# Softmax row sums in a two-layer attention kernel: the logarithm reads PSUM directly, without a VectorE copy

## What was changed

The two VectorE copies of the sums into SBUF are taken out. ScalarE takes the logarithm straight from row 64 of pb4 and of pb5, in two instructions of 512 elements in place of one of 1024. The ScalarE step no longer waits for a VectorE step of its own, but for the pair's last value product (`op_avl`). The spreading matmul waits for the two evictions and for the ScalarE step, as the reader of pb4 and pb5.

```diff
-                        def f_sums(v):
-                            v.tensor_copy(a32t[0:1, o_sums:o_sums + TC],
-                                          pb4[64:65, :])
-                            v.drain()
-                            return v.tensor_copy(
-                                a32t[0:1, o_sums + TC:o_sums + 2 * TC],
-                                pb5[64:65, :])
-                        op_sums = P.add("V", f_sums,
-                                        deps=[op_avl, pv.get(("rcpd",))],
-                                        name=f"C{L}sums{qc}.{p}")
-
                         def f_rcp(s):
-                            s.activation(a32t[0:1, o_rcf:o_rcf + 2 * TC],
-                                         a32t[0:1, o_sums:o_sums + 2 * TC], AF.Ln)
+                            s.activation(a32t[0:1, o_rcf:o_rcf + TC],
+                                         pb4[64:65, :], AF.Ln)
+                            s.drain()
+                            s.activation(a32t[0:1, o_rcf + TC:o_rcf + 2 * TC],
+                                         pb5[64:65, :], AF.Ln)
                             s.drain()
                             return s.activation(a16t[0:1, o_nrm:o_nrm + 2 * TC],
                                                 a32t[0:1, o_rcf:o_rcf + 2 * TC],
                                                 AF.Exp, scale=-1.0)
-                        op_rcp = P.add("S", f_rcp, deps=[op_sums, pv.get(("bcd",))],
+                        op_rcp = P.add("S", f_rcp, deps=[op_avl, pv.get(("bcd",))],
                                        name=f"C{L}rcp{qc}.{p}")
-                        pv[("rcpd",)] = op_rcp
+                        op_sums = op_rcp
```

## The computation

```python
for layer in (0, 1):
    xn = layernorm(x)
    s = attention(xn)          # softmax(Q K^T / 8) V, then an output projection
    g = silu(ffn(xn))          # layer 0: 16 experts, 4 per token, and a shared one; layer 1: 3072 wide
    x = x + s * g
```

## Baseline

| | before |
|---|---|
| time, median of 2 runs | 5214.2 us (5214.14 to 5214.26) |
| profiled execution: its own time, its span | 5209.66 us, 5208.1 us |
| busy: TensorE matmul, VectorE, ScalarE | 3700.3, 1374.0, 1320.9 us |
| granted TensorE clock, 0 to 2200 us (layer 0, norm and feed-forward) | 0.90 |
| granted TensorE clock, 2400 to 2800 us (layer 0, attention) | 0.81 |
| granted TensorE clock, 3400 to 4350 us (layer 1, norm and feed-forward) | 0.89 |
| granted TensorE clock, 4700 to 4950 us (layer 1, attention) | 0.84 |

### Its profile

The page is one execution under the profiler, slowest core; times in us unless marked ns, Lnnn a source line. Parts: engine busy times, 40 slices in busy tenths (PEclk is TensorE's granted clock), DMA queues, the critical chain, the costliest instruction groups (busy, mean ns, idle before and its releaser), DMA issues.

```text
span 5208.1 us, 44485 instructions; the slowest of 8 cores (5180.0 to 5208.1 us)
## 1 busy us (share of the span) xinstructions
PE 3700.3 (71%) x14712; PEld 1461.1 (28%) x14712; DVE 1374.0 (26%) x2204; ACT 1320.9 (25%) x1509; POOL 281.5 (5%) x522
## 2 busy tenths in 40 slices
PE   2256667899999999766766766626999764566665
PEld 0022223344444444322222222212444221122221
DVE  3432320230231231222222222243111124433322
ACT  1100000110110110045555554411111003444553
POOL 1000000000000000000000000011111000000000
PEclk7588889999999999888888878758999996878887
DMA  2257778444344344300111112144444201111111
GB/s 79 65 164 201 203 190 208 147 146 146 137 140 151 138 140 146 86 9 13 31 33 23 38 22 47 32 112 79 77 71 75 53 14 18 38 41 43 29 41 43
DMA packets 139087, 450.93 MB, mean 87 GB/s; under 512 B 15568, under 2 KB 15728, under 8 KB 122480
## 3 DMA queue, kind: packets, MB, share of 16 engines
q0 software_dynamic: 73632, 218.42, 20.1%
q1 hardware_dynamic: 65232, 229.67, 12.6%
HBM read 490.23 MB, written 73.40 MB: 108 GB/s over the span
## 4 chain that ended last, share of the span: by engine, by line
PE 50%; DVE 16%; DMA 14%; ACT 12%; issue 5%; DVEq 1%; SPq 0%; ACTq 0%; POOL 0%; POOLq 0%
ACT a16t L1490 8%; PE pst L745 8%; PE pst L759 7%; PE pst L861 4%; PE pb L861 4%; DMA a32t<-l_u 3%; PE pb L1437 3%; PE pb L1002 3%; PE pb L1442 2%; PE pst L938 2%; PE pst L949 2%; PE pst L1354 2%; PE pst L1460 2%; PE pst L1465 2%; DMA a16t<-s_g 2%
## 5 line engine op out<-in xcount | busy, mean ns | idle before, releaser
L1490 ACT ACTIVATE a16t<-pst 128x1024 bf16<-128x1024 f32 x832 | 852.1, 1024 | 395.3 <-PE pst L1465 317.6
L745 PE MATMUL pst<-xn_sb,a16t 128*128 128x512 bf16 x2304 | 594.2, 404 | 190.9 <-DVE a16t L693 163.1
L759 PE MATMUL pst<-xn_sb,a16t 128*128 128x512 bf16 x2304 | 555.9, 385 | 0.0
L1437 PE MATMUL pb<-a16t 128*65 128x512 bf16 x832 | 357.6, 430 | 278.4 <-DVE a16t L1586 114.8
L1460 PE MATMUL pst<-a16t 128*128 128x512 bf16 x832 | 362.2, 435 | 162.2 <-DVE a16t L1399 103.4
L780 DVE TENSOR_TENSOR a32t<-a32t,pst 128x512 f32<-128x512 f32 x256 | 176.1, 688 | 1121.4 <-PE pst L759 1115.6
L772 ACT ACTIVATE a32t<-pst 128x512 f32<-128x512 f32 x288 | 172.0, 597 | 1102.9 <-PE pst L745 1102.9
L745 PEld LDWEIGHTS pst<-xn_sb,a16t 128*128 128x128 bf16 x2304 | 226.8, 102 | 506.7 <-issue 285.6
L1465 PE MATMUL pst<-a16t 128*128 128x512 bf16 x832 | 361.1, 434 | 0.0
L1442 PE MATMUL pb<-a16t 128*65 128x512 bf16 x832 | 357.8, 430 | 0.0
L759 PEld LDWEIGHTS pst<-xn_sb,a16t 128*128 128x128 bf16 x2304 | 230.0, 100 | 288.1 <-issue 29.1
(11 more groups left out here) (157 smaller groups left out, 2962.1 us busy)
## 6 DMA issues: line engine op xcount, KB each, us to landing
a16t<-s_g POOLq DMA_DIRECT2D x108, 512.0 KB, 5.0
a16t<-s_u SPq DMA_DIRECT2D x108, 512.0 KB, 4.0
a32t<-l_u SPq DMA_DIRECT2D x32, 1024.0 KB, 10.0
a16t<-s_d SPq DMA_DIRECT2D x27, 1024.0 KB, 4.9
a16t<-s_d POOLq DMA_DIRECT2D x27, 1024.0 KB, 5.1
s_g<-a16t SPq DMA_DIRECT2D x36, 512.0 KB, 7.9
s_u<-a16t SPq DMA_DIRECT2D x36, 512.0 KB, 8.4
s_d<-a16t SPq DMA_DIRECT2D x18, 1024.0 KB, 8.1
```

The source lines that it names most:

```text
L745: li = t.matmul(pb[gp_][:, :], a16t[:, o_gb[wp] + hc * 256 + ici * 128: o_gb[wp] + hc * 256 + ici * 128 + 128], xn_sb[:, hc * T + tc * TC: ...
L759: li = t.matmul(pb[up_][:, :], a16t[:, o_ub[wp] + hc * 256 + ici * 128: o_ub[wp] + hc * 256 + ici * 128 + 128], xn_sb[:, hc * T + tc * TC: ...
L1437: t.matmul(pb4[0:65, :], a16t[:, o_vtm + kc * 65 * nvh + kva * 65: o_vtm + kc * 65 * nvh + kva * 65 + 65], a16t[:, o_pt[kp4]:o_pt[kp4] + T ...
L1490: return s.activation(a16t[:, o_pt[kp4]:o_pt[kp4] + 2 * TC], pst[kp][:, 0:1024], AF.Exp, scale=0.125)
```

## A guess before measuring

The prediction took TensorE's wait for ScalarE's reciprocal at every pair boundary to be on the path that sets the end. Removing 64 times 3.9 us, 250 us, plus 15 us of clock gave 4950 us, range 4890 to 5005.

## On the chip

New time over old: 0.9439, so faster.

The kernel with the change takes 0.9439 of the time before (95% interval 0.9426 to 0.9452), which is 4922 us for 5214.2 us. The lowest time was 4917.09 us. The profiled execution took 4962.2 us, with a span of 4960.7 us on its slowest core, core 1: there the first query matmul of layer 0 comes at 2272.0 us, against 2218.6 us on core 1 before, so what makes this execution longer than the others lies largely ahead of the attention.

A forecast was written before the change was run, and what follows sets the result against it.

The forecast's parts named there:

- What counts more is that it moves the ScalarE step.: Pair boundary: ScalarE may start when the last value product ends, after idling 10.15 us for VectorE's copies, and leaves the path.
- the first exponentials of the new pair would no longer queue behind the ScalarE step: Start of each new pair on ScalarE: its first exponentials need not wait for the reciprocal; no separate size given.
- The wait, 3.9 us less a pair and 250 us in all: TensorE idle before the spreading matmul, 4.1 us each: start 3.9 us earlier in both layers, 64 times, 250 us.
- The new start: Spreading matmul: near 2716.85 in place of 2720.75 in layer 0; 4911.7 in place of 4915.64 in layer 1.
- The three ScalarE steps: Two half logarithms and the exponential: even at 1.06 us each, done near 2712.2, before the new scores are issued.
- The clock, 15 us: Attention matmuls on TensorE: a shorter gap keeps the clock up, some tens of us possible, 15 counted.
- above all in layer 1: Where the shorter gap was expected to keep TensorE's clock up most; no separate size given.
- The other outcome, that the wait would turn up again before the first value product: Behind evictions and scaling on VectorE, leaving under 1.6 us a pair, about 5120 us; within 2% given 0.03.
- The sum, 4950 us: Whole kernel: predicted time 4950 us, range 4890 to 5005; faster by over 2% given 0.95.

## Review

### Why the prediction was right

**The main cause.** The time fell because the reciprocal of the softmax sums left the path. Before, VectorE copied the sums only after it had made the new queries, ScalarE could start only then, and TensorE stood 4.1 us at each of the 64 pair boundaries for it: 262.2 us in all on the profiled core. After the change ScalarE starts when the last value product ends and, at the two boundaries looked at, is ready 5.5 us (layer 0) and 3.1 us (layer 1) before it is needed; 21.5 us of the idle time are left. On a core that can be compared phase by phase, 241 of the 291 us that the two attentions gained are this wait.

**"What counts more is that it moves the ScalarE step."** Right, and shown from both sides. With the copies removed and PSUM read directly, but ScalarE held until the second eviction, the kernel took 0.9811 of the time before, about 5117 us, a third of the gain. With all the old instructions kept, copies too, and only listed at the end of the pair, it took 4942 and 4959 us, nearly all of it. So neither the VectorE work nor the way the logarithm reads its input was the main point; the place in VectorE's order was, and reading PSUM directly is one way out of that order. The prediction also said that the first exponentials of the new pair would no longer queue behind the ScalarE step. They no longer do, but that gave no time: TensorE's idle time that the exponentials ended was 37.6 us before and 42.1 us after.

**The wait, 3.9 us less a pair and 250 us in all.** Right: 241 us were measured. In layer 1 it was 125.5 us, as forecast. The 9 us that are missing lie in layer 0: there the spreading matmul had stood idle for only 3.7 us a pair before (119.2 us over 32), and 115.6 us of that went. The sum had also counted all 64 pairs alike; at the last pair of each layer, where no new queries cover the ScalarE step, 2.7 us of wait stay. The new start was placed behind the last score matmul in layer 0 and behind the second eviction in layer 1. The trace has the spreading matmul 0.42 us after that score matmul's start and 0.15 us after that eviction's end. The three ScalarE steps were bounded by 1.06 us each; the two half logarithms took 0.59 us, which changes nothing off the path.

**The clock, 15 us.** This term, for time that a shorter gap gives back through TensorE's clock, was mis-sized. About 50 us of the gain are matmuls that no longer run at the slow level: the granted clock in the attention rose from 0.80 to 0.87 in layer 0 and to 0.89 in layer 1, and the busy time of the same 512-column matmuls fell by 68.6 us on one core, an estimated 56 us of start-to-start time. That a pause costs clock was tried alone: with matmuls whose results nobody uses filling the old wait, the kernel took 0.9874 of the time before, about 5150 us, with the wait still there. The Trainium skill, in "TensorE: Matmul & The Clock Gate", section "What's actually happening", says that "the default state is throttled, and activity releases the throttle"; the filled wait agrees, with the matmul behind it at 389 ns in place of 585. The prediction said "above all in layer 1". That was not borne out: the clock rose somewhat more in layer 1, where the same matmuls were busy for 38.2 us less against 30.4 us in layer 0, but in time beyond the wait layer 0 gained 27.5 us and layer 1 22.3 us. Layer 0 had its full share.

**The other outcome, that the wait would turn up again before the first value product.** It did not. The first value product's idle time behind the scaling of the old outputs was 114.8 us before and 118.7 us after, so the pause of 1.73 us for the two scalings stays and does not grow.

The sum, 4950 us, was 28 us over the 4922 us that the ratio gives: the wait was put 9 us too high and the clock about 35 us too low, and the two errors partly cancel.

### What to carry to other kernels

When an engine waits on a chain through two others, look in the timeline at when each link could have started, not only at how long it takes: here two copies of 0.69 us and two ScalarE instructions of 1.06 us sat behind work for the next pair, while ScalarE had idled for 10 us. Moving a step earlier in its engine's order, or to an engine that is free at that moment, took nearly the whole wait (241 of 262 us); shortening the chain in place took a third of it. Where a pause of TensorE goes, look at the clock of the matmuls after it too: here it added about 50 us to the 241 us of the wait, a fifth.

### What the runs showed of the hardware

The time of these ScalarE instructions went by their length and not by the rows they used: from PSUM, 512 elements took 591 ns on one partition and 597 ns on 128; 1024 elements took 1055 ns on one partition (from SBUF) and 1024 ns on 128 (from PSUM).

Matmuls with only 32 columns of weights and no use for their output moved the clock: with 8 (layer 0) or 14 (layer 1) of them in a wait of about 4 us the spreading matmul behind it was recorded with 389 ns in the mean instead of 585. In layer 0 it started at the fast level although most of the added ones had been recorded at the slow one.

After the change the clock still falls at the boundary of layer 0 that is shown, where the last score matmul and the spreading matmul take 0.63 us after 0.38 us ahead of the pause, while at the layer 1 boundary shown they stay at 0.38 us; over 32 pairs each the spreading matmul took 623 and 422 ns in the mean. At the first TensorE had waited 3.2 us for the rotated queries just before, at the second 1.8 us for the queries. That the length of this wait decides is not shown: no run changed it alone.
